# Two expert layers behind an attention block, fp32, on 8 cores: the second layer of 12 of 16 experts turned round, with w2 as the stationary operand

## The chip, the cores and the metric

One Trainium2 chip, 8 cores. Each core works alone on two of the sixteen batches, with its own copy of the weights, and nothing is exchanged. The time is device microseconds of the slowest core.

## The reference

```python
x = x + attn_ref(layernorm(x))      # x (16, 512, 128), 16 heads of 8, LoRA on q, k, v, o, ALiBi slopes,
                                    # softmax over 512 keys; attn_ref(y) = y + rezero * out(y)
x = x + ffn_ref(layernorm(x))

def ffn_ref(x, gate_w, gate_b, w1, b1, w2, b2):     # C = 128, E = 8 experts, H = 256, top 2
    logits = xf @ gate_w + gate_b
    probs = softmax(logits)
    gates, expert_idx = top_k(probs, 2)
    h = relu(einsum('nc,ech->neh', xf, w1) + b1)
    expert_out = einsum('neh,ehc->nec', h, w2) + b2
    weights = einsum('nk,nke->ne', gates, one_hot(expert_idx, E))
    return einsum('ne,nec->nc', weights, expert_out)
```

All eight experts are computed for every token; the gate makes six of the eight weights zero.

## The kernel before, in words

A core has two batches b of 512 tokens, and works through both in one program written out by hand for each engine; waits are semaphores, and each engine takes its instructions in the order written. The first stage is the attention: a loop over slots t of four heads and 128 queries, in which TensorE makes scores (L646, L661) and weighs the values (L682), VectorE takes row maxima (`take_max`), ScalarE the exponentials (`exp_tile`). Small products and transposes (`pass_small`) stand between them. They share PSUM bank 7 or the ring's banks, and each waits in `fill` until the small before it in the list `SMALL` has been emptied by VectorE or ScalarE. In slots 32 to 38 batch 0 is finished: VectorE normalises it (`token_scales`, a chain of small operations from L965 to L979, and `normalise`, L997), TensorE turns it (x2_0), and the gate and the first two experts' first layer follow.

GpSimd has little to do: it ends with `negmax_rest(k)` for each group k, and after the fourth of them splits w1 into a rounded part and a remainder of fp32r (`split_w1`).

The second stage runs over n = 0 to 15, expert n % 8 of batch n // 8. TensorE makes `hidden(n)`: for each of two chunks of 128 hidden units three single-pass fp32r products with 512 columns (high by high, high by low, low by high; L705 to L707) into one of four banks. ScalarE adds the bias and takes the relu into a tile h(m), m = 2n + chunk (L952). TensorE then makes `expert_out(n - 2)` in full fp32: for each of four token tiles and both chunks a product with the h tile as the stationary operand and w2 as the moving one, 128 columns, two records each in the trace, sixteen per expert (L810), into one of three banks. The result lies with tokens on the partitions, so VectorE multiplies it by each token's weight and adds it in one operation for each token tile (`add_expert`, L1084). Batch 1's attention output, its normalisation and its gate are done in the same loop (n = 2 to 8). `pass_small("wT<b>")` turns the weights of batch b (L596) for the product with b2 (L601), which `add_b2` adds.

The order of the smalls around the change:

```python
SMALL_AFTER_HIDDEN = {2: "ctx1_0", 7: "gate1"}
SMALL_AFTER_OUT = {2: "ctx1_1", 3: "attn1", 4: "out1", 5: "wT0", 6: "x2_1", 7: "b2_0", 10: "wT1", 12: "b2_1"}
for n in range(Y_LAG, EXPERTS + Y_LAG):
    if n < EXPERTS:
        hidden(n)
    if n in SMALL_AFTER_HIDDEN:
        pass_small(SMALL_AFTER_HIDDEN[n])
    expert_out(n - Y_LAG)
    if n in SMALL_AFTER_OUT:
        pass_small(SMALL_AFTER_OUT[n])
```

## Time and profile before

| | |
|---|---|
| time, median of 3 runs | 177.21 us (176.77 to 178.0) |
| profiled execution, slowest core | span 172.8 us (core 4); the others 170.8 to 171.4 |
| TensorE | busy 165.2 us, 96% of the span |
| VectorE | busy 126.8 us, 73% |
| ScalarE | busy 106.9 us, 62% |
| GpSimd | busy 33.0 us, 19% |
| chain that ended last | TensorE 79%, VectorE 13%, ScalarE 2%, DMA 2% |
| mean granted TensorE clock | 0.990 on core 4, 0.997 to 1.000 on the others |

The span runs from the first to the last instruction of the core in one profiled execution; the timed runs hold it and 4.4 us around it (177.2 less 172.8). A core's time is that of its slowest sequence of waits, so an engine's share of busy time says where to look, and the timelines say what ended each wait. PE is TensorE, DVE VectorE, ACT ScalarE, POOL GpSimd, SP the engine whose queue issues most DMAs. Starts in the timelines are microseconds from the start of the span.

### The profile page before, as it was taken

Reading aid. Unit: us, or ns where it says so; the run is one execution under the profiler, and the core shown is the slowest. Engines: PE = TensorE matmul, PEld = TensorE weight load, DVE = VectorE, ACT = ScalarE, POOL = GpSimd, SP = SyncE. Lnnn points to the kernel's source line nnn. Section 1 sums busy time; section 2 is a strip of 40 time slices with the busy share of each in tenths; the row PEclk is TensorE's granted clock in tenths of the full one; section 3 lists DMA queues with packets and bytes.
Section 4 is the critical chain, followed back from the end, with each engine's and each line's share of the span. In section 5 each row is a group of like instructions: output and inputs, shape, how many; then the busy total and the mean of one; then the engine's idle time right before and its main releaser. Section 6 shows DMA issues by size and latency. Waiting matters only on the chain.

```text
span 172.8 us, 3407 instructions; the slowest of 8 cores (170.8 to 172.8 us)
## 1 busy us (share of the span) xinstructions
PE 165.2 (96%) x1290; PEld 97.0 (56%) x1290; DVE 126.8 (73%) x286; ACT 106.9 (62%) x206; POOL 33.0 (19%) x47
## 2 busy tenths in 40 slices
PE   6989989999998999899998999999999999999993
PEld 2534545343343343334453335569999978997892
DVE  1796999899998999989899823287278695224434
ACT  3116745899999999997969997323633533633320
POOL 8703528972100951010000100000000000000000
PEclk9999999999999999999999999699999999999999
DMA  3640231503434231401020000000000000100002
GB/s 98 137 113 2 75 97 40 190 4 96 124 87 131 64 92 45 114 13 55 0 72 0 6 4 0 0 0 6 0 0 0 4 0 0 61 0 4 0 0 63
DMA packets 9651, 7.75 MB, mean 45 GB/s; under 512 B 1793, under 2 KB 8129, under 8 KB 9570
## 3 DMA queue, kind: packets, MB, share of 16 engines
q1 hardware_dynamic: 9152, 6.54, 14.1%
q0 software_dynamic: 192, 0.92, 1.6%
q8 instruction: 10, 0.16, 0.4%
q10 hardware_dynamic: 290, 0.07, 0.3%
q14 instruction: 7, 0.06, 0.1%
HBM read 4.12 MB, written 0.52 MB: 27 GB/s over the span
## 4 chain that ended last, share of the span: by engine, by line
PE 79%; DVE 13%; ACT 2%; DMA 2%; issue 1%; DVEq 0%
PE PS L682 18%; PE PS L661 16%; PE PS L810 16%; DVE rowmax L1008 9%; PE PS L705 5%; PE PS L706 5%; PE PS L707 4%; DMA x_in<-in_x 2%; PE PS L542 2%; PE PS L712 2%; PE PS L646 2%; ACT probs L880 2%; PE PS L537 2%; PE PS L614 1%; PE PS L635 1%; PE PS L601 1%
## 5 line engine op out<-in xcount | busy, mean ns | idle before, releaser
L1008 DVE TENSOR_REDUCE rowmax<-PS 128x2 f32<-128x1024 f32 x64 | 73.8, 1217 | 3.8 <-PE PS L646 3.6
L880 ACT ACTIVATE probs<-PS 128x512 f32<-128x512 f32 x128 | 67.5, 596 | 7.5 <-PE PS L661 6.2
L682 PE MATMUL PS<-probs,V 128*32 128x256 f32 x512 | 41.1, 394 | 1.7 <-ACT full L895 1.7
L661 PE MATMUL PS<-Qst,Kst 32*128 32x512 f32 x128 | 37.0, 495 | 0.2 <-DVE full L1016 0.2
L952 ACT ACTIVATE probs<-PS,b 128x512 f32<-128x512 f32 x28 | 19.2, 687 | 21.9 <-PE PS L707 21.5
L646 PE MATMUL PS<-Kst,Qst 32*128 32x512 f32 x128 | 31.9, 493 | 0.0
L1084 DVE SCALAR_TENSOR_TENSOR x_in<-PS,weight,x_in 128x128 f32<-128x128 f32 x56 | 15.8, 344 | 19.2 <-PE PS L810 19.0
L661 PEld LDWEIGHTS PS<-Qst,Kst 32*128 32x128 f32 x128 | 16.2, 181 | 23.9 <-issue 13.3
L810 PEld LDWEIGHTS PS<-w,probs 128*128 128x128 f32 x224 | 26.8, 192 | 1.0
L810 PE MATMUL PS<-w,probs 128*128 128x128 f32 x224 | 27.0, 275 | 0.0
L682 PEld LDWEIGHTS PS<-probs,V 128*32 128x32 f32 x512 | 10.3, 108 | 17.8 <-ACT probs L880 13.4
L705 PE MATMUL PS<-whole_hi,w_hi 128*128 128x512 f32 x32 | 14.6, 456 | 0.0
L646 PEld LDWEIGHTS PS<-Kst,Qst 32*128 32x128 f32 x128 | 12.0, 181 | 3.5 <-DVE rowmax L1008 1.4
L481 POOL TENSOR_TENSOR nm_lo<-nm_whole,nm_hi 16x128 fp32r<-16x128 f32 x8 | 3.6, 446 | 53.5 <-ACT nm_hi L871 53.5
L706 PE MATMUL PS<-whole_lo,w_hi 128*128 128x512 f32 x32 | 13.1, 410 | 0.0
L712 PE MATMUL PS<-warmer 128*128 128x512 bf16 x37 | 11.7, 452 | 1.4 <-DVE warmer L960 1.4
L707 PE MATMUL PS<-whole_hi,w_lo 128*128 128x512 f32 x32 | 13.0, 406 | 0.0
L705 PEld LDWEIGHTS PS<-whole_hi,w_hi 128*128 128x128 f32 x32 | 6.3, 196 | 3.9 <-issue 2.7
L712 PEld LDWEIGHTS PS<-warmer 128*128 128x128 bf16 x37 | 3.7, 113 | 7.0 <-issue 4.3
L707 PEld LDWEIGHTS PS<-whole_hi,w_lo 128*128 128x128 f32 x32 | 6.3, 196 | 1.5
L706 PEld LDWEIGHTS PS<-whole_lo,w_hi 128*128 128x128 f32 x32 | 6.4, 200 | 0.8
L837 ACT ACTIVATE xnT<-PS 128x512 f32<-128x512 f32 x4 | 2.4, 597 | 6.8 <-PE PS L537 6.7
(108 smaller groups left out, 144.1 us busy)
## 6 DMA issues: line engine op xcount, KB each, us to landing
w<-in_w SPq DMA_DIRECT2D x2, 512.0 KB, 4.9
w<-in_w SPq DMA_DIRECT2D x4, 256.0 KB, 3.0
Kst<-whole_hi SPq DMA_DIRECT2D x14, 64.0 KB, 2.1
Qst<-whole_hi SPq DMA_DIRECT2D x14, 64.0 KB, 2.1
x_in<-in_x SPq DMA_DIRECT2D x2, 256.0 KB, 5.1
Kst<-whole_lo SPq DMA_DIRECT2D x7, 64.0 KB, 2.1
Qst<-whole_lo SPq DMA_DIRECT2D x7, 64.0 KB, 2.1
WT<-in_WT SPq DMA_DIRECT2D x1, 256.0 KB, 5.4
```

Of the source, the lines that this page charges most:

```text
L646: pe.matmul(PS[:, j, :], Qst[b][rows, g, q * P:(q + 1) * P], Kst[b][rows, g, :], start=True, stop=True)\
L661: pe.matmul(st_bank(J * w + i), Kst[b][rows, g, q * P:(q + 1) * P], Qst[b][rows, g, :], start=True, stop=True).then_inc(st_ready, 1)
L682: last = pe.matmul(ctx_bank[32 * j:32 * j + 32, queries], values[:, at:at + 32], probs[:, w % PROBS_RING, j, queries], start=first, stop=l ...
L705: pe.matmul(bank, w1_hi[:, e, cols], x_hi[b], start=True, stop=False)
L706: pe.matmul(bank, w1_hi[:, e, cols], x_lo[b], start=False, stop=False)
L707: pe.matmul(bank, w1_lo[:, e, cols], x_hi[b], start=False, stop=True).then_inc(hidden_ready, 1)
L712: pe.matmul(PS[:, bank, :], warmer[:, 0:P], warmer[:, :], start=True, stop=True)
L810: last = pe.matmul(bank[:, q * C:(q + 1) * C], h(FC * n + c)[:, q * P:(q + 1) * P], w2[:, FC * e + c, :], start=c == 0, stop=c == FC - 1)
L880: act.activation(probs[:, w % PROBS_RING, B_HEADS[i], :], st_bank(n), ACT.Exp)\
L952: act.activation(h(m), hidden_bank(m), ACT.Relu, bias=chunk_bias(m)).then_inc(h_ready, 1)
L1008: dve.reduce_max(rowmax[k % 2][:, 2 * p:2 * p + 2, q], PS[:, 2 * p:2 * p + 2, :], AX_X).then_inc(max_taken, 1)
L1084: last = dve.scalar_tensor_tensor(out=acc[b][:, q, :], in0=PS[:, bank, q * C:(q + 1) * C], scalar=weight[b][:, q, e:e + 1], in1=before[:, ...
```

## The change

For the twelve experts n = 2 to 13 the second layer is turned: w2 is the stationary operand and h the moving one, with 512 columns, so the result has channels on the partitions. Chunk 0 is made of three single-pass fp32r products from split operands (`h_hi` by a second activation on ScalarE, `h_lo` by a subtraction on GpSimd, `w2_hi` and `w2_lo` by `split_w2` on GpSimd), chunk 1 is one full fp32 product. The weight of a token is then along the free axis and equal on all partitions: the turned weights of a batch (`wT`) are written to DRAM and six of their rows are read back, each spread over 128 partitions. VectorE multiplies the result by that tile and adds it to a sum in PSUM bank 4 (`add_turned`), two operations of 128x512. ScalarE copies the sum of a batch, TensorE turns it back (`acc0`, `acc1`, four transposes each) and VectorE adds it (`add_acc`). The result banks are two where they were three, h tiles six, since the spread weights take the other six tiles of `probs`. wT is made by four transposes and wT0 and wT1 stand earlier in the order; b2 is four products of 128 columns. Experts 0, 1, 14 and 15 stay as they were. The diff, cut to its core:

```diff
-Y_BANK, Y_RING = 4, 3
+ACC_BANK = 4
+Y_BANK, Y_RING = 5, 2
 LAST_BANK = 0
+BY_TOKEN = (0, 1, EXPERTS - 2, EXPERTS - 1)
+TURNED = tuple(n for n in range(EXPERTS) if n not in BY_TOKEN)
+TURNED_OF = tuple(tuple(n for n in TURNED if n // E == b) for b in range(B))
+FIRST_BY_TOKEN = tuple(min(n for n in BY_TOKEN if n // E == b) for b in range(B))
+SPLIT_RING = 3 * FC
+SPREADS = max(len(of) for of in TURNED_OF)
+FULL_RING = PROBS_RING * J - SPREADS
+SPLIT_CHUNKS = (0,)
+SPLITS = tuple(FC * n + c for n in TURNED for c in SPLIT_CHUNKS)
+def splits_to(m):
+    return SPLITS.index(m) + 1
...
-SMALL_AFTER_HIDDEN = {2: "ctx1_0", 7: "gate1"}
-SMALL_AFTER_OUT = {2: "ctx1_1", 3: "attn1", 4: "out1", 5: "wT0", 6: "x2_1", 7: "b2_0", 10: "wT1", 12: "b2_1"}
+SMALL_AFTER_HIDDEN = {2: "ctx1_0", 3: "wT0", 7: "gate1", 9: "wT1"}
+SMALL_AFTER_OUT = {2: "ctx1_1", 3: "attn1", 4: "out1", 6: "x2_1", 7: "b2_0", 10: "acc0", 12: "b2_1", 16: "acc1"}
...
-        b2 = sb("b2", [QT * E, S])
-        wT = [sb(f"wT{b}", [QT * E, P]) for b in range(B)]
+        b2 = sb("b2", [E, C])
+        wT = [sb(f"wT{b}", [E, S]) for b in range(B)]
+        split_h = sb("split_h", [P, 2 * SPLIT_RING, S], F32R)
+        rows = nc.dram_tensor("rows", (B, E, S), F32, kind="Internal").ap()
+        weighed = sb("weighed", [P, S])
+        accT = sb("accT", [P, S])
...
-        h = lambda m: early_h[:, m * S:(m + 1) * S] if m < EARLY else probs[:, (m - EARLY) % H_RING // J, (m - EARLY) % J, :]
+        tiles = probs[:, :, :, :].rearrange("p w j s -> p (w j) s")
+        spread = lambda n: tiles[:, TURNED_OF[n // E].index(n), :]
+        h = lambda m: early_h[:, m * S:(m + 1) * S] if m < EARLY else tiles[:, SPREADS + m % FULL_RING, :]
+        h_hi = lambda m: split_h[:, m % SPLIT_RING, :]
+        h_lo = lambda m: split_h[:, SPLIT_RING + m % SPLIT_RING, :]
+        w2_hi, w2_lo = (stack[0][:, :, :].rearrange("p g s -> p (g s)").rearrange("p (k c) -> p k c", c=C) for stack in (Kst, Qst))
...
-            for b, tiles in ((0, slice(0, QT)), (1, slice(0, QT // 2)), (1, slice(QT // 2, QT))):
-                sp.wait_ge(y_added, E * (b + 1) + (1 if tiles.start else 0))
+            for b in range(B):
+                sp.wait_ge(small_emptied, small_before(f"wT{b}") + 1)
+                sp.dma_start(rows[b], wT[b][:, :]).then_inc(rows_out[b], 16)
+                sp.wait_ge(rows_out[b], 16)
+                for i, n in enumerate(TURNED_OF[b]):
+                    e = n % E
+                    if b:
+                        sp.wait_ge(y_added, TURNED_OF[b - 1][i] + 1)
+                    sp.dma_start(spread(n), rows[b, e:e + 1, :].broadcast_to([P, S])).then_inc(spread_in[i], 16)
+            for b, tiles, made, count in ((0, slice(0, QT), small_emptied, small_before("acc0") + 1),
+                                          (1, slice(0, QT // 2), out_made, 1), (1, slice(QT // 2, QT), out_made, 2)):
+                sp.wait_ge(made, count)
...
+            def split_w2():
+                pool.wait_ge(w2_in, 16 * len(W2_BEHIND))
+                pool.wait_ge(probs_ready, J * BSTEPS)
+                pool.tensor_copy(w2_hi, w2[:, :, :]).then_inc(w2_split, 1)
+                pool.wait_ge(w2_split, 1)
+                pool.tensor_tensor(w2_lo, w2[:, :, :], w2_hi.bitcast(F32), ALU.subtract).then_inc(w2_split, 1)
+            def split_h_lo(m):
+                if m - SPLIT_RING in SPLITS:
+                    pool.wait_ge(y_ready, (m - SPLIT_RING) // FC + 1)
+                pool.wait_ge(h_ready, m - EARLY + 1)
+                pool.tensor_tensor(h_lo(m), h(m), h_hi(m).bitcast(F32), ALU.subtract).then_inc(h_split, 1)
...
+            split_w2()
+            for m in SPLITS:
+                split_h_lo(m)
...
-                    last = pe.transpose(small[0:QT * E, 0:P], weight[b][:, :, :].rearrange("p q e -> p (q e)"), ident[:, :])
+                    for q in range(QT):
+                        last = pe.transpose(small[0:E, q * P:(q + 1) * P], weight[b][:, q, :], ident[:, :])
+                elif kind.startswith("acc"):
+                    fill(name)
+                    pe.wait_ge(acc_copied, b + 1)
+                    for q in range(QT):
+                        last = pe.transpose(small[:, q * P:(q + 1) * P], accT[:, q * P:(q + 1) * P], ident[:, :])
                 elif kind == "b2":
                     fill(name)
                     pe.wait_ge(b_in, 16 * 2)
-                    last = pe.matmul(small, wT[b][:, :], b2[:, :], start=True, stop=True)
+                    last = tokens_times(small, wT[b], b2[:, :], C)
...
-                h_made(pe, FC * (n + 1) - 1)
+                if n in BY_TOKEN:
+                    h_made(pe, FC * (n + 1) - 1)
                 if n == 0:
                     pe.wait_ge(w2_in, 16 * len(W2_BEHIND))
                     h_made(pe, EARLY - 1)
                     pe.wait_ge(probs_ready, J * STEPS)
-                if Y_BANK + n == CTX_BANK:
+                if n < Y_RING and Y_BANK + n == CTX_BANK:
                     pe.wait_ge(ctx_copied, B * PAIRS)
                 if n >= Y_RING:
                     pe.wait_ge(y_added, n - Y_RING + 1)
+                if n in TURNED:
+                    if n == TURNED[0]:
+                        pe.wait_ge(w2_split, 2)
+                    for c in range(FC):
+                        m, k = FC * n + c, FC * e + c
+                        h_made(pe, m)
+                        if m not in SPLITS:
+                            last = pe.matmul(bank, w2[:, k, :], h(m), start=c == 0, stop=c == FC - 1)
+                            continue
+                        pe.matmul(bank, w2_hi[:, k, :], h_hi(m), start=c == 0, stop=False)
+                        pe.matmul(bank, w2_lo[:, k, :], h_hi(m), start=False, stop=False)
+                        pe.wait_ge(h_split, splits_to(m))
+                        last = pe.matmul(bank, w2_hi[:, k, :], h_lo(m), start=False, stop=c == FC - 1)
+                    last.then_inc(y_ready, 1)
+                    return
...
-                act.activation(wT[b][:, :], small_of(f"wT{b}")[0:QT * E, 0:P], ACT.Copy).then_inc(small_emptied, 1)
+                act.activation(wT[b][:, :], small_of(f"wT{b}")[0:E, :], ACT.Copy).then_inc(small_emptied, 1)
+            def copy_acc(b):
+                act.wait_ge(y_added, TURNED_OF[b][-1] + 1)
+                if b:
+                    act.wait_ge(small_filled, small_before(f"acc{b - 1}") + 1)
+                act.activation(accT[:, :], PS[:, ACC_BANK, :], ACT.Copy).then_inc(acc_copied, 1)
+            def make_h(m):
+                n = m // FC
+                act.wait_ge(hidden_ready, m + 1)
+                bias = chunk_bias(m)
+                if m in SPLITS:
+                    if m - SPLIT_RING in SPLITS:
+                        act.wait_ge(y_ready, (m - SPLIT_RING) // FC + 1)
+                    act.activation(h_hi(m), hidden_bank(m), ACT.Relu, bias=bias)
+                if m - FULL_RING in SPLITS:
+                    act.wait_ge(h_split, splits_to(m - FULL_RING))
+                elif m - FULL_RING >= EARLY:
+                    act.wait_ge(y_ready, (m - FULL_RING) // FC + 1)
+                act.activation(h(m), hidden_bank(m), ACT.Relu, bias=bias).then_inc(h_ready, 1)
...
-                if n == 6:
-                    copy_weights_turned(0)
                 if n == 7:
                     copy_small("x2_1", xnT[1][:, :])
-                if n == 11:
+                if n == 10:
                     copy_weights_turned(1)
                 for m in range(FC * n, FC * (n + 1)):
-                    act.wait_ge(hidden_ready, m + 1)
-                    if m - EARLY >= H_RING:
-                        act.wait_ge(y_ready, n - H_RING // FC + 1)
-                    act.activation(h(m), hidden_bank(m), ACT.Relu, bias=chunk_bias(m)).then_inc(h_ready, 1)
+                    make_h(m)
                 if n == 7:
                     exp_logits(1)
+                if n == 10:
+                    copy_acc(0)
+            copy_acc(1)
...
+            def add_turned(n):
+                b, e = n // E, n % E
+                bank, sum_bank = PS[:, Y_BANK + n % Y_RING, :], PS[:, ACC_BANK, :]
+                first = n == TURNED_OF[b][0]
+                dve.wait_ge(y_ready, n + 1)
+                dve.wait_ge(spread_in[TURNED_OF[b].index(n)], 16 * (b + 1))
+                if first and b:
+                    dve.wait_ge(acc_copied, b)
+                if first:
+                    dve.tensor_tensor(sum_bank, bank, spread(n), ALU.mult).then_inc(y_added, 1)
+                else:
+                    dve.wait_ge(y_added, n)
+                    link(dve.tensor_tensor(weighed[:, :], bank, spread(n), ALU.mult))
+                    dve.tensor_tensor(sum_bank, sum_bank, weighed[:, :], ALU.add).then_inc(y_added, 1)
+            def add_acc(b, n):
+                dve.wait_ge(small_filled, small_before(f"acc{b}") + 1)
+                dve.wait_ge(y_added, n + 1)
+                dve.tensor_tensor(acc[b][:, :, :], small_of(f"acc{b}").rearrange("p (q c) -> p q c", q=QT), acc[b][:, :, :], ALU.add)\
+                   .then_inc(small_emptied, 1)
+                dve.wait_ge(small_emptied, small_before(f"acc{b}") + 1)
             def add_expert(n):
                 b, e = n // E, n % E
+                if n in TURNED:
+                    add_turned(n)
+                    return
...
-                if e == 0:
+                if n == FIRST_BY_TOKEN[b]:
                     dve.wait_ge(weight_ready, b + 1)
                 else:
                     dve.wait_ge(y_added, n)
-                before, bank = acc[b] if e else X1[b], Y_BANK + n % Y_RING
+                before, bank = acc[b] if n != FIRST_BY_TOKEN[b] else X1[b], Y_BANK + n % Y_RING
...
+                to = X1[b] if n < FIRST_BY_TOKEN[b] else acc[b]
+                dve.tensor_tensor(to[:, :, :], small_of(f"b2_{b}").rearrange("p (q c) -> p q c", q=QT), to[:, :, :], ALU.add)\
...
+                if n == EXPERTS + 1:
+                    add_acc(1, n - Y_LAG - 1)
+                add_expert(n - Y_LAG)
+                if n == 11:
+                    add_acc(0, n - Y_LAG)
                 if n == 13:
-                    add_b2(1, n - Y_LAG - 1)
-                add_expert(n - Y_LAG)
+                    add_b2(1, n - Y_LAG)
```

## Rows read from the trace of the kernel before

**Rows 1.** Timeline of TensorE, core 4 (start us, duration us, line, shapes, count).

```profile
143.91 1.95 PE L810 MATMUL PS<-w,probs 128*128 128x128 f32 x16
145.62 0.48 PE L705 MATMUL PS<-whole_hi,w_hi 128*128 128x512 f32 x1
...
146.17 0.40 PE L707 MATMUL PS<-whole_hi,w_lo 128*128 128x512 f32 x1
146.40 0.39 PE L705 MATMUL PS<-whole_hi,w_hi 128*128 128x512 f32 x1
...
147.10 1.95 PE L810 MATMUL PS<-w,probs 128*128 128x128 f32 x16
```

**Rows 2.** Cores (span, mean granted clock), and busy times by window, core 4.

```profile
core 5: 171.3 us, clock 0.999
...
core 4: us, PE busy (x) PEld busy (x) DVE busy (x) ACT busy (x) POOL busy (x), PEclk, DMA share, GB/s
108.00:112.00 4.00, 4.00 (x16) 2.14 (x16) 0.75 (x1) 1.66 (x5) 0.00 (x0) 0.57 0.00 0
```

**Rows 3.** Timeline of TensorE: fp32 products of 512 columns and what follows.

```profile
15.00 0.59 PE L635 MATMUL PS<-xnT,WT 128*128 128x512 f32 x1
15.43 0.38 PE L712 MATMUL PS<-warmer 128*128 128x512 bf16 x1
...
138.18 1.12 PE L601 MATMUL PS<-b,wT 32*128 32x512 f32 x2
139.23 0.50 PE L705 MATMUL PS<-whole_hi,w_hi 128*128 128x512 f32 x1
```

**Rows 4.** Timeline of TensorE: four transposes and what follows.

```profile
133.57 0.60 PE L537 MATMUL PS<-ident,xn 128*128 128x128 f32 x4
133.92 0.48 PE L705 MATMUL PS<-whole_hi,w_hi 128*128 128x512 f32 x1
```

**Rows 5.** Timelines of GpSimd, VectorE and TensorE around 97 us, with L974 later.

```profile
97.10 0.45 POOL L481 TENSOR_TENSOR nm_lo<-nm_whole,nm_hi 16x128 fp32r<-16x128 f32 x1 [10.47 <-ACT nm_hi L871]
...
97.17 0.40 DVE L974 TENSOR_SCALAR nr<-mv 128x4 f32<-128x4 f32 x1
...
97.81 0.16 DVE L977 TENSOR_TENSOR nr<-nr 128x4 f32<-128x4 f32 x1
...
99.58 1.11 DVE L997 TENSOR_SCALAR xn<-X,mv,nr 128x128 f32<-128x128 f32 x4
...
129.47 0.17 DVE L974 TENSOR_SCALAR nr<-mv 128x4 f32<-128x4 f32 x1
...
103.36 0.66 PE L537 MATMUL PS<-ident,xn 128*128 128x128 f32 x4
```

**Rows 6.** Timeline of GpSimd: an h_lo-sized subtraction, and the split of w1.

```profile
17.04 1.27 POOL L442 TENSOR_TENSOR whole_lo<-full,whole_hi 128x512 fp32r<-128x512 f32 x1 [1.59 <-ACT whole_hi L858]
...
56.30 1.88 POOL L427 CAST w_hi<-w 128x2048 fp32r<-128x2048 f32 x1
58.26 4.55 POOL L429 TENSOR_TENSOR w_lo<-w,w_hi 128x2048 fp32r<-128x2048 f32 x1
```

**Rows 7.** Timeline of ScalarE: the two activations of one expert.

```profile
120.27 1.40 ACT L952 ACTIVATE probs<-PS,b 128x512 f32<-128x512 f32 x2 [2.67 <-PE PS L707]
```

**Rows 8.** DMA issues: tiles, queue, count, KB each, us to landing.

```profile
w<-in_w SPq DMA_DIRECT2D x4, 256.0 KB, 3.0
Kst<-whole_hi SPq DMA_DIRECT2D x14, 64.0 KB, 2.1
...
x_in<-in_x SPq DMA_DIRECT2D x2, 256.0 KB, 5.1
```

**Rows 9.** Timeline of VectorE among the experts.

```profile
127.44 0.68 DVE L1022 TENSOR_TENSOR X<-PS,X 128x512 f32<-128x512 f32 x1
...
131.66 1.11 DVE L997 TENSOR_SCALAR xn<-X,mv,nr 128x128 f32<-128x128 f32 x4
...
140.24 0.19 DVE L1055 TENSOR_REDUCE tiny<-gates 128x4 f32<-128x32 f32 x1
...
142.81 1.12 DVE L1084 SCALAR_TENSOR_TENSOR x_in<-PS,weight,x_in 128x128 f32<-128x128 f32 x4
```

More of the change, by code:

```diff
@@ L99, in small_in_slot @@
     return names
-SMALL_AFTER_HIDDEN = {2: "ctx1_0", 7: "gate1"}
-SMALL_AFTER_OUT = {2: "ctx1_1", 3: "attn1", 4: "out1", 5: "wT0", 6: "x2_1", 7: "b2_0", 10: "wT1", 12: "b2_1"}
+SMALL_AFTER_HIDDEN = {2: "ctx1_0", 3: "wT0", 7: "gate1", 9: "wT1"}
+SMALL_AFTER_OUT = {2: "ctx1_1", 3: "attn1", 4: "out1", 6: "x2_1", 7: "b2_0", 10: "acc0", 12: "b2_1", 16: "acc1"}
 SMALL_IN_DRAIN = [n for t in range(STEPS, SLOTS) for n in small_in_slot(t)]
 SMALL = [n for t in range(-1, SLOTS) for n in small_in_slot(t)] + \
-        [d[n] for n in range(EXPERTS) for d in (SMALL_AFTER_HIDDEN, SMALL_AFTER_OUT) if n in d]
+        [d[n] for n in range(EXPERTS + Y_LAG) for d in (SMALL_AFTER_HIDDEN, SMALL_AFTER_OUT) if n in d]
 def small_before(name):
@@ L286, in layer @@
         hidden_ready, early_h_ready, h_ready = sem("hidden_ready"), sem("early_h_ready"), sem("h_ready")
+        w2_split, h_split = sem("w2_split"), sem("h_split")
+        rows_out = [sem(f"rows{b}_out") for b in range(B)]
+        spread_in = [sem(f"spread{i}_in") for i in range(SPREADS)]
+        acc_copied = sem("acc_copied")
+        out_made = sem("out_made")
         y_ready, y_added = sem("y_ready"), sem("y_added")
@@ L939, in _ @@
                 if n == 4:
+                    copy_weights_turned(0)
                     copy_small("attn1", attnT)
-                if n == 6:
-                    copy_weights_turned(0)
                 if n == 7:
                     copy_small("x2_1", xnT[1][:, :])
-                if n == 11:
+                if n == 10:
                     copy_weights_turned(1)
                 for m in range(FC * n, FC * (n + 1)):
-                    act.wait_ge(hidden_ready, m + 1)
-                    if m - EARLY >= H_RING:
-                        act.wait_ge(y_ready, n - H_RING // FC + 1)
-                    act.activation(h(m), hidden_bank(m), ACT.Relu, bias=chunk_bias(m)).then_inc(h_ready, 1)
+                    make_h(m)
                 if n == 7:
                     exp_logits(1)
+                if n == 10:
+                    copy_acc(0)
+            copy_acc(1)
         @block.vector
@@ L1077, in add_expert @@
                     dve.wait_ge(y_added, n)
-                before, bank = acc[b] if e else X1[b], Y_BANK + n % Y_RING
+                before, bank = acc[b] if n != FIRST_BY_TOKEN[b] else X1[b], Y_BANK + n % Y_RING
                 for q in range(QT):
                     if n == EXPERTS - 1 and q == QT // 2:
-                        last.then_inc(y_added, 1)
+                        last.then_inc(out_made, 1)
                         bank = LAST_BANK
@@ L1086, in add_expert @@
                                                     op0=ALU.mult, op1=ALU.add)
-                last.then_inc(y_added, 1)
+                last.then_inc(out_made if n == EXPERTS - 1 else y_added, 1)
             def add_b2(b, n):
@@ L1092, in add_b2 @@
                 dve.wait_ge(y_added, n + 1)
-                dve.tensor_tensor(acc[b][:, :, :], small_of(f"b2_{b}").rearrange("p (q c) -> p q c", q=QT), acc[b][:, :, :], ALU.add)\
+                to = X1[b] if n < FIRST_BY_TOKEN[b] else acc[b]
+                dve.tensor_tensor(to[:, :, :], small_of(f"b2_{b}").rearrange("p (q c) -> p q c", q=QT), to[:, :, :], ALU.add)\
                    .then_inc(small_emptied, 1)
@@ L1226 @@
     arrays["w2"] = ffn("w2")
-    per_token_tile = np.zeros((QT, E, QT, C), ffn("b2").dtype)
-    for q in range(QT):
-        per_token_tile[q, :, q, :] = ffn("b2")
-    arrays["b2"] = per_token_tile.reshape(QT * E, S)
+    arrays["b2"] = ffn("b2")
     for name in ("ident", "slopes", "consts"):
```

## The prediction

> **What bounds the kernel now.** I read the busy table first (it stands in the table above): TensorE is busy for 96% of the span and ends 79% of the chain of waits, VectorE 13%. The kernel has two stages. Up to about 109 us the attention runs; from there to 170 us the experts run, and there the timeline of TensorE is what to look at. Between expert 6 and the end of expert 15 its records stand back to back: one expert's first layer (six single-pass products) and the second layer of another (sixteen records of 128 columns) come every 3.19 us [rows 1]. So in that stage only two things can move the end: TensorE's own work, and a wait put into its queue, which is in program order. After its last record there is a fixed end (two thirds of a microsecond of VectorE, then the last store), which the change leaves alone. The profiled execution is 172.8 us on core 4, the median of the three timed runs is 177.2 us; I add my sum to both alike. Core 4 is the slowest because it alone was granted 0.57 of the clock, which is mostly the 1.2 GHz level, from 108 to 112 us, behind products on 32 rows; the other cores kept 2.4 GHz there, and core 5 ended 1.5 us earlier [rows 2]. That is the price of one such loss.
>
> **TensorE's own work.** The six products of the first layer start 0.23 us apart [rows 1], 1.40 us in all, so the sixteen records take 3.19 - 1.40 = 1.79 us. For a turned expert three products are single-pass, 3 x 0.23 = 0.70 us. The fourth is a full fp32 product with 512 columns, two records. In the prologue such a record with all 128 rows took 0.43 us to the next start [rows 3], so 0.86 us. Sum 1.56, gain 0.23 us, times 12 is 2.7 us. The other bound is the b2 product, also two records of 512 columns but on 32 rows: 1.05 us from start to start [rows 3]. With it the gain is 0.04 us, 0.5 us in all. I take 2.7: between products on the same rows the records [rows 1] show the next weights loaded beside the running product, and the b2 product changes the rows of the array. Added: a transpose takes as long as a record of 128 columns, 1.79/16 = 0.11 us (four take 0.35 to the next start, which the fourth runs into [rows 4]), so four take 0.44 against 0.11 for one. Twice for the weights (+0.66) and twice for the turned sums (+0.88). b2 becomes eight short records where two long ones stood, on few rows as before; eight at 0.11 with the same two changes of rows give the same time, I take 0. So TensorE's work falls by 2.7 - 0.66 - 0.88 = 1.1 us (bounds: 1.1 less, 1.1 more). That is all that the change can give here; everything else is waits.
>
> **The split of w2 on GpSimd, at 97.5 us.** It stands behind the last negmax_rest, which ends at 97.55 [rows 5]; its two conditions were met long before (w2 was issued at 87, batch 0's probabilities end in the first half). Its twin, the split of w1 of the same size, took 1.88 us for the copy and 4.55 us for the subtraction [rows 6]. So GpSimd is busy from 97.5 to 104.2. At that time VectorE runs token_scales and normalise of batch 0, a chain that ends at 100.7, and TensorE comes to the transposes x2_0 at 103.36 [rows 5]: 2.6 us of slack. Whether GpSimd disturbs VectorE is shown by one pair of rows: the tiny tensor_scalar L974 takes 0.40 us at 97.17, while GpSimd's small subtraction runs from 97.10 to 97.55, and 0.17 us at 129.47 with GpSimd idle [rows 5]. It ended 0.02 us after GpSimd did: it was held for as long as GpSimd's operation ran. So I hold SBUF-only operations of VectorE back until GpSimd's operation is over. L975 then waits for the copy's end, 99.4; it gets in while GpSimd waits for its own semaphore, 0.08 us [rows 6]; the Newton step L977 comes behind the start of the subtraction and waits to 104.2. From there the rest of the chain takes 100.69 - 97.81 = 2.88 us [rows 5], ends at 107.1, and x2_0, wanted at 103.36, costs **3.8 us**. Behind the waiting transposes stand all further scores, ScalarE's exponentials and the first expert, so nothing covers it. If only the tensor_scalar form is held, the Newton steps run on, normalise waits to 104.2, ends at 105.3, and the stall is 2.0. If nothing is held it is 0. The Trainium skill (SBUF — State Buffer, "Who interferes with whom") says the same more widely: one pair of ports is shared by VectorE and GpSimd, is held for a whole instruction, and is wanted by VectorE's copies, casts and tensor_scalars and by its operations with two SBUF inputs when GpSimd reads SBUF. L974 agrees for the first kind; for the second no row speaks. By the page the stall is 3.8.
>
> **The waits among the experts**, in the order of the old timeline (times without the 3.8):
> - wT0 moves ahead of expert 1's second layer, at 120.8, where VectorE is still scaling ctx1_1 (ends 120.98). Wait 0.3.
> - The spread weights of batch 0. ScalarE has three activations of 0.70 per expert now [rows 7]; wT0 is copied at 122.95, the rows go out (2.1 us for 64 KB between SBUF and SBUF, I take 2.0) and come back in 256 KB (3.0 for w2; upper bound 5.1, x at the start) [rows 8]. First one there at 127.95, against 126.8 when expert 2's product is ready. VectorE then adds it (0.69), and goes to add_out, token_scales and normalise: 5.3 us from 127.44 to 132.77 in the old timeline, the end of the four operations that start at 131.66 [rows 9]. That alone ends at 134.0, x2_1 on TensorE is due at 133.55.
> - Each h_lo is a subtraction of 1.27 us on GpSimd [rows 6] after ScalarE's second activation. By ScalarE's times those of experts 5 and 6 lie at 129.95 to 131.25 and 132.9 to 134.2: across L974 and the Newton chain. Held twice, VectorE ends at 135.7. x2_1 waits **2.2** (0.5 without any holding).
> - Then VectorE adds experts 3 and 4 (1.45 each, two passes of 0.69), and split_x(1) at 138.7 meets expert 7's subtraction (138.5 to 139.8). The gate bank is empty at 141.2 and b2_0 behind it on TensorE, due at 139.95, waits **1.3** (0.1 without).
> - gate_weights(1), 2.6 us [rows 9], meets expert 8's subtraction: wT1, which now stands ahead of expert 7's second layer, waits **0.8** (0 without).
> - acc0 on TensorE waits for ScalarE's copy of the sum, which is queued behind three activations of expert 10: first activation 0.98 us after that expert's first record, then 2.1 and 0.6, so 3.7 us after it, where TensorE is there after 2.97. **0.7.**
> - acc1: expert 13's two passes on VectorE (1.45), the copy (0.6) and the hand-overs take 2.4 us, expert 14's second layer hides 1.8. **0.6.** VectorE's turned adds themselves (1.45 per 2.97 us) are no bound, nor is the ring of two product banks; batch 1's spread weights are a microsecond late for VectorE alone.
>
> **Sum:** -1.1 + 0.3 + 3.8 + 2.2 + 1.3 + 0.8 + 0.7 + 0.6 = +8.6 us. 172.8 + 8.6 = 181.4 for the profiled execution, 177.2 + 8.6 = **185.8 us**.
>
> **The rivals.**
> - *Only the tensor_scalar and copy forms are held.* For: the one row that shows holding is of that form. x2_0 costs 2.0, wT1 nothing: 8.6 - 1.8 - 0.8 = +6.0, 183.2 us.
> - *Nothing of weight is held*, L974 being something else, or GpSimd giving way. Against: it ended with GpSimd's operation. -1.1 + 0.3 + 0.5 + 0.1 + 0.7 + 0.6 = +1.1, 178.3 us.
> - *Faster: TensorE's work alone decides.* If the turned weights come back in under 4 us and ScalarE's copies find it idle, the handovers shrink below TensorE's cover: -1.1, 176.1 us, still within 1%. It is over 1% faster only where the slowest core also keeps its clock, 1.5 less [rows 2]: 174.6 us. It decides once the six waits together are under 1.1 us; three of them rest on orders in queues, which speaks against it.
> - *A longer path still:* a spread transfer of 5.1 us instead of 3.0 puts x2_1 up to 2.1 later, 187.9 us; or TensorE, idle for 3.8 us at x2_0, loses its clock for one such stretch on the slowest core as well, 1.5 more, 187.3 us. Today's rows show a loss only behind sparse products, none behind a stop of that length.
>
> **How the numbers follow.** Forecast 0.42, tensor_scalar only 0.20, nothing held 0.15, faster or TensorE alone 0.07 (about half of it over 1%), longer 0.16. The range reaches from nothing held to the longer cases, 178.5 to 188.0, and leaves about half of "nothing held" and the faster ones below it and some of the longer ones above. A change of 1% (1.8 us) is about what a measurement of this kernel can tell from none. Faster by over 1%: 0.04. Within 1%: 0.17. Slower: 0.79.
>
> **What would show it.** In the profile of the changed kernel: L975 or L977 of the chain at 97 us should have one record of over 4 us, x2_0 start near 107, TensorE's first slice without work there; the twelve turned experts should take 1.56 us on TensorE; x2_1, b2_0, wT1, acc0, acc1 should stand behind gaps of 2.2, 1.3, 0.8, 0.7 and 0.6. If the Newton chain keeps its 0.2 us steps beside the split of w2, the main term is wrong and the time is near 178. If the fp32 product takes over 1 us, the gain is gone.

## The result, and the profile after

The changed kernel takes 194.03 us (median of four executions, 193.9 to 198.03) against 177.5 for the kernel before beside it: a ratio of 1.098, 95% interval 1.089 to 1.107. It is slower, as forecast, but by 16.5 us where 8.6 were forecast, and 6 us outside the range. A ratio here compares undisturbed executions alone and not the two medians (their quotient is 1.093); in experiments 5 to 10 those of the kernel before are the ones of 173.3 to 174.2 us, which makes the ratios larger by nearly 0.02. Nearly all that was left out of the sum is TensorE's clock.

First the list of cores, in which no core has its full clock now; before, seven of the eight were at 0.997 or more.

```profile
core 5: 183.4 us, clock 0.963
core 6: 192.2 us, clock 0.919
```

Next the timelines of core 6, the slowest one, around 97 us (start, duration, line), VectorE and then GpSimd. L1075 and L1078 are the lines that were L974 and L977 in [rows 5].

```profile
97.25 2.22 DVE L1075 TENSOR_SCALAR nr<-mv 128x4 f32<-128x4 f32 x1
99.50 0.17 DVE L1076 TENSOR_SCALAR nr<-nr 128x4 int32<-128x4 int32 x1
99.70 4.39 DVE L1078 TENSOR_TENSOR nr<-nr 128x4 f32<-128x4 f32 x1
...
105.71 1.12 DVE L1098 TENSOR_SCALAR xn<-X,mv,nr 128x128 f32<-128x128 f32 x4
...
97.55 1.88 POOL L477 CAST Kst<-w 128x2048 fp32r<-128x2048 f32 x1
99.52 4.56 POOL L479 TENSOR_TENSOR Qst<-w,Kst 128x2048 fp32r<-128x2048 f32 x1
```

Two operations of 512 numbers last 2.22 and 4.39 us: the first ends with GpSimd's copy (99.47 against 99.43), the other with its subtraction (104.09 against 104.08). One is a tensor_scalar, the other a tensor_tensor whose inputs lie in SBUF, so both forms are held. The first operation starts while GpSimd's small subtraction (97.16 to 97.61) still runs, and is held on through the copy behind it (97.55 to 99.43). The Trainium skill (SBUF — State Buffer, "Who interferes with whom") names both forms, and for both the trace agrees.

TensorE on the same core: its waits (in brackets, the idle time and what ended it), then two turned experts (L881, L882, L884 and the pair L879), with the start of the next first layer (L771).

```profile
106.97 1.09 PE L597 MATMUL PS<-ident,xn 128*128 128x128 f32 x4 [3.49 <-DVE xn L1098]
144.87 1.09 PE L597 MATMUL PS<-ident,xn 128*128 128x128 f32 x4 [3.59 <-DVE xn L1098]
167.67 0.63 PE L662 MATMUL PS<-ident,accT 128*128 128x128 f32 x4 [0.28 <-ACT accT L930]
...
169.53 0.39 PE L881 MATMUL PS<-split_h,Kst 128*128 128x512 f32 x1
169.76 0.39 PE L882 MATMUL PS<-split_h,Qst 128*128 128x512 f32 x1
169.99 0.39 PE L884 MATMUL PS<-split_h,Kst 128*128 128x512 f32 x1
170.22 1.02 PE L879 MATMUL PS<-probs,w 128*128 128x512 f32 x2
170.68 0.80 PE L771 MATMUL PS<-whole_hi,w_hi 128*128 128x512 f32 x1
...
172.47 0.39 PE L881 MATMUL PS<-split_h,Kst 128*128 128x512 f32 x1
```

The period is 172.47 - 169.53 = 2.94 us against 3.19 [rows 1]: 0.25 gained per turned expert. The two stops of 3.5 us are ahead of x2_0 and x2_1, and what follows them stands in the busy times by window of core 6 (the third column from the end is the granted clock):

```profile
104.00:112.00 8.00, 5.03 (x27) 2.23 (x27) 3.63 (x15) 2.79 (x6) 0.07 (x1) 0.64 0.01 2
112.00:120.00 8.00, 8.00 (x39) 4.24 (x40) 1.62 (x5) 2.29 (x5) 0.00 (x0) 0.50 0.00 0
...
144.00:152.00 8.00, 7.13 (x22) 5.93 (x23) 4.99 (x12) 2.78 (x5) 1.26 (x1) 0.50 0.00 0
152.00:160.00 8.00, 8.00 (x21) 5.25 (x20) 5.50 (x22) 1.95 (x3) 1.27 (x1) 0.50 0.00 0
...
168.00:176.00 8.00, 7.71 (x35) 5.46 (x34) 4.17 (x6) 3.69 (x6) 2.54 (x2) 1.00 0.74 214
```

Behind each stop TensorE runs at 0.50, the 1.2 GHz level, through at least one whole line of 8 us, and is shown as busy through it: 21 records from 152 to 160 us, where 35 of the same stage fit from 168 to 176. TensorE's share of busy time (92%) hides this, since slow records are long. The Trainium skill (TensorE: Matmul & The Clock Gate, "HAM oscillation — how this bites in real kernels") describes this pattern: a wait for data takes the clock, and the work behind the wait is what runs cold. The trace agrees.

The slow stretch is not equally long everywhere. Behind x2_0 it lasts about 14 us on seven cores and 17 on core 3. Behind x2_1 it lasts about 17 us on cores 2 and 6, 10 on cores 1 and 7, and 3 on cores 0 and 3. Core 3 has the same stop there as core 2 (3.78 and 3.77 us), and its span is 187.1 us against 192.2:

```profile
144.00:152.00 8.00, 6.63 (x29) 5.24 (x30) 6.29 (x15) 2.68 (x5) 1.28 (x1) 0.79 0.00 0
152.00:160.00 8.00, 7.41 (x32) 5.05 (x31) 6.62 (x25) 4.29 (x7) 2.67 (x2) 1.00 0.01 2
```

Core 5 has the first loss and not the second. Its timeline lists all waits of TensorE from 104 us to the end:

```profile
106.64 1.08 PE L597 MATMUL PS<-ident,xn 128*128 128x128 f32 x4 [3.50 <-DVE xn L1098]
142.52 0.63 PE L597 MATMUL PS<-ident,xn 128*128 128x128 f32 x4 [1.80 <-DVE xn L1098]
147.43 1.15 PE L602 MATMUL PS<-b,wT 8*128 8x128 f32 x8 [0.44 <-DVE logits L1146]
153.88 0.60 PE L657 MATMUL PS<-ident,weight 128*8 128x128 f32 x4 [0.76 <-DVE weight L1168]
159.25 0.63 PE L662 MATMUL PS<-ident,accT 128*128 128x128 f32 x4 [0.28 <-ACT accT L930]
178.10 0.63 PE L662 MATMUL PS<-ident,accT 128*128 128x128 f32 x4 [0.45 <-ACT accT L930]
```

They add up to 7.2 us, 7.5 with wT0, which starts 0.50 us behind the product ahead of it instead of 0.23. With 1.0 less work (below, the fifth experiment) that is +6.5. The core is 183.4 - 171.3 = 12.1 us longer than the same core before [rows 2], so 5.6 went to the clock behind x2_0. The cores are unequal at x2_1: TensorE stops for 1.80 us on cores 4 and 5, 2.97 on core 0, and 3.59 to 3.78 on the other five. The reason is in core 6's timelines, here the issue of the spread rows, VectorE's first use of them and one held operation; the last line is from the list of DMA issues between 128 and 140 us (median us to landing at its end).

```profile
131.79 2.73 SPq L429 DMA_DIRECT2D probs<-rows  x6
...
137.83 0.70 DVE L1180 TENSOR_TENSOR PS<-PS,probs 128x512 f32<-128x512 f32 x1 [5.53 <-DMA probs<-rows]
...
140.68 1.11 DVE L1076 TENSOR_SCALAR nr<-nr 128x4 int32<-128x4 int32 x1
...
probs<-rows SPq DMA_DIRECT2D x6, 256.0 KB, 6.4
```

The first row is used 6.0 us after its issue began (137.83 - 131.79), twice the 3.0 assumed from [rows 8], while six such transfers are in flight together. On cores 4 and 5 it is used after 3.7 and 3.3 us, on the others after 5.3 to 6.7.

### The profile page after: what moved, and what is told of

Its sections match the earlier page's. It is cut to its first block, busy times and chain, and to the rows that moved or that the text cites. A ratio compares the mean times of both kernels' runs of the same rounds, so it can differ in the third digit from the quotient of the medians.

```text
span 192.2 us, 3238 instructions; the slowest of 8 cores (183.4 to 192.2 us)
## 1 busy us (share of the span) xinstructions
PE 176.8 (92%) x1184; PEld 95.9 (50%) x1184; DVE 138.2 (72%) x262; ACT 114.6 (60%) x220; POOL 54.7 (28%) x61
## 4 chain that ended last, share of the span: by engine, by line
PE 62%; DVE 23%; DMA 8%; ACT 4%; issue 2%; DVEq 0%
PE PS L748 14%; PE PS L727 13%; DVE rowmax L1109 10%; DMA probs<-rows 6%; PE PS L778 6%; PE PS L602 4%; PE PS L771 3%; PE PS L879 3%; PE PS L773 3%; PE PS L772 3%; DVE nr L1078 3%; PE PS L892 2%; PE PS L597 2%; PE PS L712 2%; DMA rows<-wT 2%
## 5 line engine op out<-in xcount | busy, mean ns | idle before, releaser
L748 PE MATMUL PS<-probs,V 128*32 128x256 f32 x512 | 42.6, 407 | 1.7 <-ACT full L998 1.7
L727 PE MATMUL PS<-Qst,Kst 32*128 32x512 f32 x128 | 38.1, 513 | 0.2 <-DVE full L1117 0.2
L486 POOL TENSOR_TENSOR split_h<-probs,split_h 128x512 fp32r<-128x512 f32 x12 | 15.3, 1271 | 59.9 <-ACT probs L944 59.9
L939 ACT ACTIVATE split_h<-PS,b 128x512 fp32r<-128x512 f32 x12 | 8.2, 687 | 21.7 <-PE PS L773 21.6
L944 ACT ACTIVATE probs<-PS,b 128x512 f32<-128x512 f32 x28 | 18.1, 685 | 2.7 <-PE PS L773 2.7
L771 PE MATMUL PS<-whole_hi,w_hi 128*128 128x512 f32 x32 | 18.0, 562 | 0.0
L1183 DVE TENSOR_TENSOR weighed<-PS,probs 128x512 f32<-128x512 f32 x10 | 6.9, 691 | 11.5 <-PE PS L879 11.2
L879 PE MATMUL PS<-probs,w 128*128 128x512 f32 x24 | 14.0, 668 | 0.0
L778 PE MATMUL PS<-warmer 128*128 128x512 bf16 x37 | 12.1, 462 | 1.4 <-DVE warmer L1061 1.4
L597 PE MATMUL PS<-ident,xn 128*128 128x128 f32 x16 | 3.4, 354 | 7.1 <-DVE xn L1098 7.1
L771 PEld LDWEIGHTS PS<-whole_hi,w_hi 128*128 128x128 f32 x32 | 6.9, 217 | 4.7 <-issue 2.8
L1180 DVE TENSOR_TENSOR PS<-PS,probs 128x512 f32<-128x512 f32 x2 | 1.4, 700 | 11.0 <-DMA probs<-rows 11.0
```

The lines of the kernel that those rows point to most:

```text
L486: pool.tensor_tensor(h_lo(m), h(m), h_hi(m).bitcast(F32), ALU.subtract).then_inc(h_split, 1)
L727: pe.matmul(st_bank(J * w + i), Kst[b][rows, g, q * P:(q + 1) * P], Qst[b][rows, g, :], start=True, stop=True).then_inc(st_ready, 1)
L748: last = pe.matmul(ctx_bank[32 * j:32 * j + 32, queries], values[:, at:at + 32], probs[:, w % PROBS_RING, j, queries], start=first, stop=l ...
L771: pe.matmul(bank, w1_hi[:, e, cols], x_hi[b], start=True, stop=False)
L778: pe.matmul(PS[:, bank, :], warmer[:, 0:P], warmer[:, :], start=True, stop=True)
L879: last = pe.matmul(bank, w2[:, k, :], h(m), start=c == 0, stop=c == FC - 1)
```

## The experiments

They stand in the order in which they were run; "stop" is idle time of TensorE ahead of a small. The kernel before took 177.06 us beside experiments 1 to 4, 176.84 beside 5 to 8 and 176.78 beside 9 and 10.

**1. The split of w2 earlier.** Behind the seventh of the eight groups of `negmax_rest`, not the last.

```diff
+                if k == 6:
+                    split_w2()
...
-            split_w2()
```

> The changed kernel with the split of w2 on GpSimd moved from behind the eighth negmax_rest to behind the seventh (about 90 to 97 us), when VectorE only takes row maxima from PSUM. Theory A (GpSimd holds VectorE's SBUF operations; TensorE then stops for 3.5 us at x2_0 and its clock falls to one half behind the stop, which costs another 5.4): the gap at x2_0 is gone, the granted clock stays near 1.0 from 104 to 120 us, the time falls by about 9 us to 185. Rival B (the stop is GpSimd's, but the clock falls for another reason): only the stop goes, 190.5. Rival C (the chain is late for a reason that isn't GpSimd): unchanged, 194.

181.97 us, ratio 1.027 (1.016 to 1.038): 12 us less than the changed kernel, and 3 less than the theory gave. Core 0's timelines:

```profile
92.17 4.55 POOL L479 TENSOR_TENSOR Qst<-w,Kst 128x2048 fp32r<-128x2048 f32 x1
...
97.50 0.16 DVE L1079 TENSOR_TENSOR nr<-nr 128x4 f32<-128x4 f32 x1
...
133.50 0.63 PE L598 MATMUL PS<-ident,xn 128*128 128x128 f32 x4 [1.80 <-DVE xn L1099]
```

The same operations, done at another moment, hold nobody that matters; the stop at x2_0 is gone and the clock is 1.00 from 96 to 128 us on every core. The 3 us beyond the theory lie at x2_1: the stops there are still up to 3.77 us, but the clock falls behind them on two cores only (3 and 4), for about 3 us. The place of the split, not its length, made the largest term.

**2. The stop filled.** Ahead of x2_0, 16 bf16 products that nobody reads keep TensorE at work.

```diff
+                        if name == "x2_0":
+                            pe.wait_ge(max_taken, 2 * STEPS)
+                            keep_warm(16)
                         pass_small(name)
```

> The changed kernel with 16 products of 512 columns on the constant tile put into TensorE's queue ahead of x2_0, into a PSUM bank that is free there. They take 3.46 us, as long as the stop. They compute nothing that is used. Theory A: x2_0 starts at 107.0 as before, but the clock stays at its full level behind it, and the time falls by the 5.4 us of the slow stretch, to 188.6. Rival B: the clock falls anyway, 194.

186.07 us (184.37 to 187.61), 8 less than the changed kernel, where 5.4 were expected. In its profiled execution the clock is 1.00 from 100 to 136 us on all cores; cores 3, 5 and 6 lose it later, behind x2_1, where six cores of the changed kernel do.

**3. The kernel before with the split alone.** Its w2 is split behind the last `negmax_rest`, and nothing uses the result.

```diff
+            split_w2()
```

> The kernel before with one part of the change alone: the split of w2 on GpSimd at the place where the change has it. Nobody reads its result. Theory A: L975 and L977 of the chain are held to 99.4 and 104.1, x2_0 stops TensorE for 3.5 us, the clock falls behind it for 5.4 us, less the 1.5 us that the slowest core loses there today: 177.5 + 3.5 + 5.4 - 1.5 = 185. With the stop alone and no fall of the clock: 181. Rival C: 177.5.

186.2 us (182.43 to 186.76), 9.1 more from nothing but two GpSimd operations. In the execution of 182.43 us no core lost its clock in the attention, and against those of the kernel before of which the same holds (173.3 to 174.2, experiment 6) it is 8 to 9 more as well. Stops of 3.48 to 3.52 us at x2_0 on all eight cores, each with a loss behind it. Core 5 by window:

```profile
104.00:112.00 8.00, 5.38 (x29) 2.58 (x29) 3.35 (x13) 2.77 (x5) 0.00 (x0) 0.52 0.01 2
112.00:120.00 8.00, 8.00 (x39) 3.89 (x39) 1.98 (x5) 2.29 (x5) 0.00 (x0) 0.50 0.00 0
```

**4. The first spread row ahead of the other five.** SP waits until it has landed.

```diff
+                    if i == 0:
+                        sp.wait_ge(spread_in[0], 16 * (b + 1))
```

> The changed kernel, but the first spread row of a batch is waited for before the other five transfers are issued. Theory A (six transfers of 256 KB share the DMA engines, so the first lands 6.0 us after its issue; VectorE is late with normalise of batch 1, and TensorE stops for 3.6 us at x2_1 on most cores and loses its clock again): the first lands in about 3 us, the gap at x2_1 shrinks to under 1 us (2 where the h_lo subtractions hold VectorE), the second slow stretch is gone, and the slowest core's time falls by 3 + 7 us to 184. Rival D (a spread row takes 6 us by itself, reading one row 128 times): it lands at the same time, unchanged 194 or later.

192.69 us, ratio 1.089 (1.075 to 1.102): 1.3 less, where 10 were expected. The first row is used sooner, 3.4 to 4.9 us after its issue where it was 3.3 to 6.7, so a row does not take 6 us by itself, but it takes more than the 3 expected. The stops at x2_1 shrink to 1.80 to 2.58 us, and behind them cores 1, 2, 3, 5 and 6 keep the clock; the spans of those five are 183.3 to 185.5. But the later rows of batch 1 now come late, and b2_1 waits for VectorE (core 7), with a clock of 0.65 in the window behind. Core 4 had lost its clock once in the attention as well. Both took 190.7 us, and the slowest core is the time.

```profile
169.78 1.59 PE L604 MATMUL PS<-b,wT 8*128 8x128 f32 x8 [2.92 <-DVE x_in L1192]
```

**5. Edits 1 and 4 together.**

> The changed kernel with the split of w2 earlier and the first spread transfer alone. Theory A: neither stop of over 3 us is left, so no slow stretch follows one. On a core without any loss of clock the span is that of the kernel before (171.3) less 1.1 for TensorE's work plus the waits that the run with the earlier split showed (0.3 at wT0, 1.8 at x2_1, 0.4 at b2_0, 0.8 at wT1, 0.3 at acc0, 0.5 at acc1): 174.3. The time, of the slowest core, 178 to 180. Rival (slow stretches come by chance on eight cores, whatever the stops): 182, as with the earlier split alone.

183.4 us, ratio 1.055 (1.047 to 1.063): no better than edit 1 alone, for the same reason: in the profiled execution core 5 waits 2.47 us at b2_1, loses its clock behind it (and once before), and is the slowest with 179.9. Its use is another: cores 0, 2, 4 and 7, with a clock of 1.00 and no wait at b2_1, end at 173.8 to 174.5, so what is left can be added up. Core 7:

```profile
133.37 0.63 PE L600 MATMUL PS<-ident,xn 128*128 128x128 f32 x4 [1.81 <-DVE xn L1101]
138.28 1.15 PE L605 MATMUL PS<-b,wT 8*128 8x128 f32 x8 [0.45 <-DVE logits L1149]
144.74 0.60 PE L660 MATMUL PS<-ident,weight 128*8 128x128 f32 x4 [0.76 <-DVE weight L1171]
150.11 0.63 PE L665 MATMUL PS<-ident,accT 128*128 128x128 f32 x4 [0.28 <-ACT accT L933]
...
168.95 0.63 PE L665 MATMUL PS<-ident,accT 128*128 128x128 f32 x4 [0.45 <-ACT accT L933]
```

Waits 3.75 and 0.3 at wT0, span 174.3 against 171.3 before [rows 2], +3.0: so TensorE's work fell by 1.0 us (1.1 forecast), give or take 0.3, as the spans of the cores before differ by that much.

**6. No single-pass product.** Both chunks in full fp32, so nothing is split on GpSimd and ScalarE has two activations per expert again.

```diff
-SPLIT_CHUNKS = (0,)
+SPLIT_CHUNKS = ()
...
-            split_w2()
```

> The changed kernel with both chunks of a turned expert as full fp32 products: no split of w2, no h_hi, no h_lo, so GpSimd has nothing to do among the experts. TensorE takes 1.72 us for a turned expert instead of 1.56 (1.79 before). Theory A (what held VectorE was GpSimd): no long record in either chain of normalise, no stop at x2_0; x2_1 waits only for the spread row; b2_0, wT1 and acc0 do not wait, acc1 0.5. On an undisturbed core 171.3 - 0.8 + 1.5 + 0.3 + 0.5 to 3 at x2_1 + 0.5 = 173.3 to 176; time 178 to 181, at or below the kernel with single-pass products and both repairs. Rival E (VectorE is late by its own two passes per expert, not by being held): the waits at x2_1, b2_0 and wT1 stay as they are, 2 us slower than the kernel with both repairs.

179.82 us, ratio 1.035 (1.031 to 1.039). VectorE's chain runs in steps of 0.16 us and the period is 3.12 us (core 0: 157.84 to 160.96), 0.07 gained per expert. At x2_1 four cores have no stop, the others 1.05 to 1.44. The slowest core, 5, is another matter:

```profile
core 5: 178.0 us, clock 0.971
24.00:96.00 72.00, 69.96 (x637) 29.75 (x637) 64.72 (x60) 59.69 (x122) 20.57 (x20) 0.93 0.24 69
```

It lost its clock for a stretch in the attention, before anything that the change touches. The kernel before does this too: in its executions of 177 us one or more cores show 0.971 and 175 us; two whose worst core shows 0.980 take 175.4 and 175.6, and those with all cores at 0.990 or more 173.3 to 174.2. So 175.3 to 178.0 is the step from like to like, 2.7 us.

**7. Two experts fewer turned.** Edit 1, and experts 2 and 3 by token as before.

```diff
-BY_TOKEN = (0, 1, EXPERTS - 2, EXPERTS - 1)
+BY_TOKEN = (0, 1, 2, 3, EXPERTS - 2, EXPERTS - 1)
```

> The changed kernel with the split of w2 earlier, and experts 2 and 3 by token as before: 10 turned experts, the first of batch 0 is expert 4, so the spread row is wanted 6 us later. Theory A (the first spread row delays normalise of batch 1): VectorE goes to add_out and normalise without waiting for a transfer; at x2_1 only the holding by h_lo of expert 4 is left or nothing; TensorE's work is 0.5 more than with twelve. On an undisturbed core 171.3 - 0.6 + 0.3 + 0.5 (x2_1) + 0.4 + 0.8 + 0.3 + 0.5 = 173.5, no slow stretch at 135 to 150 on any core, time 177.5 to 179. If the rows are not the cause, x2_1 keeps its wait of 1.8 to 3.7.

179.96 us, ratio 1.037 (1.033 to 1.041), a little above what was expected. No spread row is wanted ahead of x2_1 any more, and the stop there is still 1.38 us, now from the holding by h_lo alone. Core 1, VectorE and GpSimd:

```profile
128.17 1.15 DVE L1076 TENSOR_SCALAR nr<-mv 128x4 f32<-128x4 f32 x1
...
131.34 1.98 DVE L1099 TENSOR_SCALAR xn<-X,mv,nr 128x128 f32<-128x128 f32 x4
...
128.02 1.27 POOL L486 TENSOR_TENSOR split_h<-probs,split_h 128x512 fp32r<-128x512 f32 x1 [2.80 <-ACT probs L945]
131.20 1.26 POOL L486 TENSOR_TENSOR split_h<-probs,split_h 128x512 fp32r<-128x512 f32 x1 [1.90 <-ACT probs L945]
```

Two subtractions hold the chain for 1.15 - 0.17 and 1.98 - 1.11 [rows 5], 1.85 us in all, of which some slack hides 0.5. The cause named in theory A, the first spread row, is therefore only part of the stop.

**8. Both stops filled.** Edit 2, and 16 such products ahead of x2_1.

```diff
                 elif kind == "x2":
                     fill(name)
+                    if b == 1:
+                        keep_warm(16, SMALL_BANK)
```

> The changed kernel with sixteen products on the constant tile ahead of x2_0 and sixteen more ahead of x2_1, nothing else: both stops stay as long as they are, TensorE only has unused work in them. Theory A: no core shows a slow stretch behind either; spans 178 to 181 by how late the first spread row is, time 183 to 185, 10 us less than the changed kernel. Rival B: the clock falls anyway and the time stays at 192 or more.

183.25 us, ratio 1.055 (1.048 to 1.061). All eight cores keep a mean clock of 0.999 or more and lie within 178.1 to 180.8, though every stop is still there, as filler. (Where the stop at x2_1 is short the filler adds time of its own: on core 4 VectorE is done at 137.37 us, and x2_1 starts behind the filler at 138.42.) Core 6, to be held against its windows above:

```profile
112.00:120.00 8.00, 8.00 (x64) 5.39 (x57) 5.86 (x25) 3.38 (x7) 0.61 (x1) 1.00 0.01 3
...
144.00:152.00 8.00, 7.38 (x31) 5.02 (x30) 6.65 (x24) 4.27 (x7) 2.62 (x2) 1.00 0.01 2
```

Against the kernel before beside it this is +6.4, where the changed kernel has +16.5: about 10 us of the result were the clock behind the two stops and nothing else.

**9. Edits 6 and 4 together.**

> No single-pass product (no splits at all on GpSimd), and the first spread row of each batch is waited for before the other five are issued. Without single-pass products TensorE stood idle ahead of x2_1 for 0 us on four cores and for 1.05 to 1.44 us on cores 1, 3 and 5. Theory A: what is left of that stop is the landing of the first spread row among six in flight, so it falls to under 0.3 us on every core, the spans without a clock loss come to 172 to 173, and the time to 178.5 to 179.5 (before 177), since a core that loses its clock once in the attention still sets it. Theory B: the stop comes from the order of VectorE's work behind that row, stays at 1 us or more on some cores, and the time stays at 179.8. On the other side the five later rows of batch 1 come later: a wait of 0.5 to 2.5 us ahead of b2_1 would take the gain back.

182.01 us, ratio 1.048 (1.037 to 1.060): slower than edit 6 alone. The stop at x2_1 is gone on seven cores and 0.44 us on the eighth, as theory A said; and b2_1 takes it back, as feared, with waits of 0.94 to 2.55 us on four cores. Core 6:

```profile
157.37 2.07 PE L603 MATMUL PS<-b,wT 8*128 8x128 f32 x8 [2.55 <-DVE x_in L1189]
...
160.00:168.00 8.00, 8.00 (x22) 4.79 (x21) 2.10 (x4) 2.75 (x4) 0.00 (x0) 0.77 0.00 0
```

Experiments 1, 5, 6 and 9 and the changed kernel make a square. Splits and six rows at once: stops of 1.80 to 3.78 us at x2_1 (the changed kernel; 1.80 to 3.77 in experiment 1). Splits, first row alone: 1.80 to 2.18 (experiment 5; 1.80 to 2.58 in experiment 4). No splits, six at once: 0 to 1.44. Neither: 0 to 0.44. Two causes, then: the splits with some 1.8 us and the six rows in flight with up to 2. On core 7 of experiment 5 the splits' holding is 1.3 us (0.49 and 1.12 us for operations of 0.17 and 0.16). The other 0.5 is an estimate: without single-pass products TensorE takes 3.12 - 2.94 = 0.18 us more for each of the three turned experts ahead of x2_1 and comes to it later. A later issue of the rows is not the cause: core 0 issues them at 122.15 us in experiment 5, and without splits at 121.50 in experiment 6 and at 122.28 in experiment 9.

**10. The kernel before, with the split, and the stop filled.** Edit 3 and edit 2.

> The kernel before with the split of w2 on GpSimd added and the stop at x2_0 filled with 16 short bf16 products on TensorE (3.6 us). The same without the filler took 186.2. Theory A: of those 9 us the stop itself is 3.5 and the rest is the clock behind it: the granted clock stays at 1.00 from 104 to 136 us on every core and the time is 180 to 181.5. Theory B: the split delays more than the one chain, or the filler costs as much as it saves: 183 or more.

180.85 us, ratio 1.041 (1.036 to 1.046), against 186.2 without the filler. Core 3's filler, and its clock:

```profile
103.48 3.63 PE L723 MATMUL PS<-warmer 128*128 128x512 bf16 x16
107.08 0.63 PE L548 MATMUL PS<-ident,xn 128*128 128x128 f32 x4
...
112.00:120.00 8.00, 8.00 (x62) 5.12 (x61) 5.47 (x24) 3.30 (x7) 0.00 (x0) 1.00 0.00 1
```

The five cores that kept the clock end at 174.0 to 175.0, which is 171.3 and the stop of 3.5. Core 5 did not keep it on the whole stretch, which the expectation asked of every core: it shows 0.58 from 112 to 116 us, as core 4 of the kernel before does four microseconds earlier without any stop [rows 2]. So the stop costs 3.5 by itself, and the clock behind it 9.1 - 4.1 = 5.0 (each against the kernel before beside it).

## Why the prediction was wrong, step by step

- **TensorE's own work:** -1.1 forecast, -1.0 measured as what is left in experiment 5, with 0.25 per turned expert for 0.23. Part of that closeness is luck: twelve times 0.25 is 3.0 where 2.7 were forecast, so the added transposes and b2 come out at 2.0 where 1.5 were forecast, each give or take 0.3.
- **GpSimd's holding at x2_0:** right in mechanism and place, and nearly in size. The operation held to the copy's end was L974 and not L975 behind it, which changes nothing; the Newton step was held to 104.1, the stop was 3.5. The forecast of 104.2 and 3.8 was an addition a little too high: from 97.55, [rows 6] give 104.06, and a stop of 3.6. The rivals of "tensor_scalar only" and "nothing held" are out.
- **The clock behind that stop: the step that failed.** The prediction had it as a rival on one core at 1.5 us, the price of the loss behind sparse products [rows 2], and argued that no row shows a loss behind a stop. But after the start the kernel before has no wait of TensorE above 0.7 us (cores 4 and 5), so its rows could not speak against it. A loss costs what it lasts, and no row said that this one would be as short as the one at 108 us: it lasted 14 to 17 us. Behind x2_0 it came on every core of every run with the stop unfilled, and cost 5.0 to 5.6.
- **x2_1:** 2.2 forecast, 1.80 to 3.78 measured. Nearly right where the row landed in under 4 us (1.80); the landing was taken from transfers of the same size [rows 8] that do not run six together, and came up to 6.7 us after issue. On its own that is 1.6 too little. But behind the stops of 2.97 us and more the clock fell a second time, on six cores: with x2_1 filled as well as x2_0, the time fell by another 2.8 us (186.07 to 183.25, experiments 2 and 8).
- **The small waits:** wT0 0.3 (0.3 forecast), b2_0 0.44 (1.3), wT1 0.76 (0.8), acc0 0.28 (0.7), acc1 0.45 (0.6); together 2.2 against 3.7. b2_0 is the one that was mis-sized.
- **The base:** 4.4 us were taken as what lies around a span. Here 192.2 gives 194.03, so it is 1.8; the rest of the 4.4 was a core with a lost clock in other executions, which is why +20.9 on core 6 shows as +16.5 in the medians.

The sum with measured terms, for core 6: -1.0 (work) + 0.3 (wT0) + 3.5 (x2_0) + 5.6 (its clock) + 3.6 (x2_1) + 0.3 (acc0) + 0.3 (b2_1) + 0.45 (acc1) = 13.0. The span is 20.9 longer than 171.3, so some 8 went to the clock behind x2_1 (it shows 0.50 for about 17 us). That last figure is a remainder and not measured by itself on that core, and the 5.6 is taken over from core 5.

What stays open, first: why the first row lands 3.3 us after issue on some cores and 6.7 on others in the same program. Traffic of the other cores is a guess. For it: in the changed kernel core 4, which comes to its rows 4 us later than the rest, waits 3.7 us only. Against it: in experiment 6 core 5 comes 3.4 us later than the rest and waits 5.5. No run settles it. Second: why the half clock lasts 3 us behind x2_1 on one core and 17 on another, after stops of the same length.

None of the ten versions reaches the kernel before. The nearest are experiments 6 and 7, 3 us behind by their medians: what is gained on TensorE, 12 times 0.07 or 10 times 0.25, is less than the added transposes and the waits that are left, at x2_1 and acc1 above all.

## What to carry to other kernels

A stop of TensorE has two prices: its length, and the clock behind it. In a forecast, give each new stop a second term with a chance of its own (here none of 1.8 us at x2_1 had it, all from 3.4 us on did), and ask which other term could lengthen it; the cheapest repair is to move what causes the stop, the next to fill it with products that nobody reads. Before a large GpSimd operation is put anywhere, look what VectorE does beside it: the same 6.5 us left TensorE without a stop at 90 us (experiment 1) and cost 9 us at 97.5 (experiment 3).

## What the runs showed of the hardware

- Which stops lose the clock: all 24 of 3.48 to 3.52 us at x2_0 (the changed kernel, experiments 3 and 4) did. At x2_1 those of 1.80 to 1.82 us never did; between 1.98 and 3.20 us some did and some did not (3.17 did not on two cores and did on another, experiment 2); from 3.38 us on all did. At b2_1, whose products stand on 8 rows, 0.94 us was enough on core 5 in experiment 9, and 2.02 was not on core 0 there. The runs show no sharp length.
- The half clock behind a stop can last much longer than the stop: 14 to 17 us behind x2_0 in the changed kernel, with TensorE shown as busy, and 3, 10 or 17 us behind x2_1. Stops of 3.77 and 3.78 us there had 17 us behind them on core 2 and 3 us on core 3.
- A VectorE operation of 0.16 us whose two inputs lie in SBUF lasted 4.39 us beside GpSimd's subtraction, and a tensor_scalar of 0.17 us lasted 2.22 beside its copy; each ended within 0.04 us of GpSimd's.
- The split costs GpSimd itself nothing: 4.56 us beside VectorE's waiting operations, 4.55 alone [rows 6].
